# Two FFN passes: the int8-valued activations transposed by a crossbar DMA instead of by TensorE

## The edit

Each of t1 and t2 becomes one transposing DMA per tile from the SBUF tile of quantized values to another SBUF tile, issued by SyncE; in each of the two kinds a transfer waits for the one before it. The PSUM tiles for transposes go away, q2T gets a second buffer. The 1536 is now taken off by VectorE in place, before the transfer, with one instruction for q1 and one for q2. t1 of the next tile is issued earlier in the round, right behind its quantization, and t2 right behind its own.

```diff
--- before.py
+++ after.py
@@ -53,6 +53,9 @@
 
     def dma(self, sem, dst, src, waits=()):
         return self.queue("sync", lambda q: q.dma_start(dst, src), sem, 16, waits)
+
+    def dma_t(self, sem, dst, src, waits=()):
+        return self.queue("sync", lambda q: q.dma_start_transpose(dst, src), sem, 16, waits)
 
     def tok(self, sem):
         return (sem, self.count[sem])
...
@@ -339,14 +342,12 @@
                 hg = psb("_h", [128, F])
                 sqj = psb("_sqj", [128, 2048], BF16)
                 q2 = [psb(f"_q2{i}", [128, F], F16) for i in range(2)]
-                q2T = psb("_q2T", [128, F], F16)
+                q2T = [psb(f"_q2T{i}", [128, F], F16) for i in range(2)]
                 bnb = psb("_bnb", [128, 12])
                 cols = [psb(f"_col{i}", [128, 32]) for i in range(3)]
                 pm = [ph.enter_context(nc.psum_tensor(f"{name}_pm{i}", [128, 1024], F32))
                       for i in range(2)]
                 po = ph.enter_context(nc.psum_tensor(f"{name}_po", [128, 1024], F32))
-                pt = [ph.enter_context(nc.psum_tensor(f"{name}_pt{i}", [128, 1024], F16))
-                      for i in range(2)]
 
                 with nc.Block(name) as blk:
                     dma("sW", b1c[:], bass.AP(b1_in.tensor, 0, [[0, 128], [1, F]]), entry)
@@ -410,9 +411,11 @@
                             op0=ALU.max, op1=ALU.mult), waits=[mx])
                         s1 = put("vector", lambda v: v.reciprocal(col(j, S1), col(j, S1)),
                                  waits=[a])
-                        tj["q1"] = put("scalar", lambda s: s.activation(
+                        tj["q1s"] = put("scalar", lambda s: s.activation(
                             q1[:], xc[:], AF.Copy, scale=col(j, S1), bias=1536.0),
-                            waits=[s1, prev.get("t1")])
+                            waits=[s1, prev.get("q1T")])
+                        tj["q1"] = put("vector", lambda v: v.tensor_single_scalar(
+                            q1[:], q1[:], 1536.0, op=ALU.subtract), waits=[tj["q1s"]])
                         a = put("gpsimd", lambda g: g.tensor_scalar(
                             col(j, VV), col(j, VAR), 1.0 + EPS, EPS * EPS,
                             op0=ALU.mult, op1=ALU.add), waits=[tj["mv"]])
@@ -424,26 +427,13 @@
                         tj["c1"] = put("gpsimd", lambda g: g.tensor_tensor(
                             col(j, C1), col(j, C1), wM1[:], op=ALU.mult), waits=[a])
 
-                    def transp(src_fn, dst_fn, waits_pe, waits_act):
-                        i = pt_n[0] % 2
-                        pt_n[0] += 1
-                        for c in range(8):
-                            a = put("tensor", lambda t, c=c: t.transpose(
-                                pt[i][:, c * 128:(c + 1) * 128], src_fn(c), ident_h[:]),
-                                waits=(waits_pe + [pt_free[i]]) if c == 0 else [])
-                        ev = put("scalar", lambda s: s.activation(
-                            dst_fn(), pt[i][:], AF.Copy, bias=-1536.0),
-                            waits=[a] + waits_act)
-                        pt_free[i] = ev
-                        return a, ev
-
                     def t1(j):
                         if j >= NT:
                             return
                         prev2 = T[j - 2] if j >= 2 else {}
-                        T[j]["t1"], T[j]["q1T"] = transp(
-                            lambda c: q1[:, c * 128:(c + 1) * 128], lambda: q1T[j % 2][:],
-                            [T[j]["q1"]], [prev2.get("mm1")])
+                        T[j]["q1T"] = sch.dma_t(
+                            "sX1", q1T[j % 2][:].rearrange("p (k t) -> p k t", k=8), q1[:],
+                            [T[j]["q1"], prev2.get("mm1"), T[j - 1]["q1T"] if j else None])
 
                     def mm1(j, p):
                         tj = T[j]
@@ -505,7 +495,11 @@
                             tj["q2"] = put("vector", lambda v, sl=sl: v.tensor_scalar(
                                 q2[j % 2][:, sl], hg[:, sl], col(j, S2), 1536.0,
                                 op0=ALU.mult, op1=ALU.add),
-                                waits=[tj["s2"], prev2.get("t2")])
+                                waits=[tj["s2"], prev2.get("q2T")])
+                        tj["hfree"] = tj["q2"]
+                        tj["q2"] = put("vector", lambda v: v.tensor_single_scalar(
+                            q2[j % 2][:], q2[j % 2][:], 1536.0, op=ALU.subtract),
+                            waits=[tj["q2"]])
 
                     def scale2b(j):
                         tj = T[j]
@@ -523,12 +517,12 @@
                         tj["c2"] = put("gpsimd", lambda g: g.tensor_tensor(
                             col(j, C2), col(j, C2), wM2h[:], op=ALU.mult), waits=[a])
 
-                    def t2(j, g):
-                        prev = T[j - 1] if j >= 1 else {}
-                        T[j]["t2"], T[j]["q2T%d" % g] = transp(
-                            lambda c: q2[j % 2][:, g * 1024 + c * 128:g * 1024 + (c + 1) * 128],
-                            lambda: q2T[:, g * 1024:(g + 1) * 1024],
-                            [T[j]["q2"]], [prev.get("mm2")])
+                    def t2(j):
+                        prev2 = T[j - 2] if j >= 2 else {}
+                        T[j]["q2T"] = sch.dma_t(
+                            "sX2", q2T[j % 2][:].rearrange("p (k t) -> p k t", k=32),
+                            q2[j % 2][:],
+                            [T[j]["q2"], prev2.get("mm2"), T[j - 1]["q2T"] if j else None])
 
                     def mm2(j, g):
                         tj = T[j]
@@ -537,10 +531,10 @@
                             for n in range(2):
                                 a = put("tensor", lambda t, fc=fc, n=n: t.matmul(
                                     po[:, n * 512:(n + 1) * 512],
-                                    q2T[:, fc * 128:(fc + 1) * 128],
+                                    q2T[j % 2][:, fc * 128:(fc + 1) * 128],
                                     w2T[:, fc * D + n * 512:fc * D + (n + 1) * 512],
                                     start=(fc == 0), stop=(fc == 31)),
-                                    waits=[tj["q2T%d" % g], po_free[0] if g == 0 else None]
+                                    waits=[tj["q2T"], po_free[0] if g == 0 else None]
                                     if c == 0 and n == 0 else [])
                         tj["mm2"] = a
 
@@ -575,15 +569,13 @@
                             mm1(j, 1)
                             evict1(j, 1)
                         quant1(j + 1)
+                        t1(j + 1)
                         if cur:
                             square(j, 0)
                             gmax(j, 0)
                             mm1(j, 2)
                             evict1(j, 2)
                             gmax(j, 1)
-                        if pre:
-                            t2(j - 1, 0)
-                            t2(j - 1, 1)
                         if cur:
                             mm1(j, 3)
                             evict1(j, 3)
@@ -592,14 +584,12 @@
                             scale2(j)
                         if pre:
                             mm2(j - 1, 0)
-                            t2(j - 1, 2)
                             mm2(j - 1, 1)
-                            t2(j - 1, 3)
                             mm2(j - 1, 2)
-                        t1(j + 1)
                         if cur:
                             square(j, 1)
                             quant2(j)
+                            t2(j)
                             scale2b(j)
                         if pre:
                             mm2(j - 1, 3)
```

More of the change, by code:

```diff
@@ L102, in build_program @@
     xs2 = nc.dram_tensor("xs2", [B_core, S_seq, D], F32, kind="Internal").ap()
-    sch = Sched(nc, ["sC", "sW", "sLA", "sLB", "sOA", "sOB", "sT", "sV", "sS", "sG"]
+    sch = Sched(nc, ["sC", "sW", "sLA", "sLB", "sOA", "sOB", "sX1", "sX2", "sT", "sV", "sS", "sG"]
                 + [f"sR{i}" for i in range(24)])
```

## What the kernel has to compute

```python
def bitlinear(x, w, b):
    xq = act_quant(rmsnorm(x))     # q = clip(round(x * 127/max|x|), -128, 127), per token
    wq = weight_quant(w)           # ternary, one scale per matrix
    return einsum('bsd,fd->bsf', xq, wq) + b
def ffn(x):                        # D = 1024, F = 4096
    h = gelu(bitlinear(x, w1, b1), approximate=False)
    return bitlinear(h, w2, b2)
x = x + 0.5 * ffn(layernorm(x))
x = x + griffin(layernorm(x))      # two gate matmuls, a scan along the sequence
x = x + 0.5 * ffn(layernorm(x))
```

## The kernel as it stood

| | |
|---|---|
| time, median of 3 runs | 5083.19 us (5081.79 to 5087.07) |
| span of the profiled execution, slowest core | 5082.5 us (cores 5073.0 to 5082.5) |
| TensorE matmul busy | 4611.5 us, 91% |
| VectorE busy | 3042.1 us, 60% |
| ScalarE busy | 2487.5 us, 49% |
| chain that ended last: TensorE, ScalarE, VectorE, DMA | 82%, 7%, 3%, 1% |
| granted TensorE clock, 300 to 1900 us (first FFN pass) | 1.00 of full speed |
| DMA share in the same stretch | 0.09 to 0.10 |

### Profiler output for the unedited kernel

How to read it: one execution, slowest core, us unless ns; L and a number is a source line. 1 busy time by engine, 2 the same in 40 slices (tenths; PEclk the granted TensorE clock), 3 DMA queues, 4 the chain that set the end, 5 groups by cost and what they waited for, 6 DMA issues and landing times.

```text
span 5082.5 us, 73965 instructions; the slowest of 8 cores (5073.0 to 5082.5 us)
## 1 busy us (share of the span) xinstructions
PE 4611.5 (91%) x27783; PEld 2517.0 (50%) x27783; DVE 3042.1 (60%) x4014; ACT 2487.5 (49%) x2854; POOL 698.2 (14%) x1414
## 2 busy tenths in 40 slices
PE   2579999999999999988888886999999999999999
PEld 2434444444444444446666663444444444444444
DVE  5655555555555555547777775555555555555554
ACT  3444444444444444437777773444444444444443
POOL 0021111111111111100000001111111111111111
PEclk8789999999999999989999997999999999999999
DMA  7510001000000110011222211000110000011000
GB/s 233 166 54 34 34 34 42 34 34 34 34 34 34 39 37 34 34 50 67 84 90 88 89 67 62 34 34 34 41 35 34 34 34 34 34 37 39 34 34 26
DMA packets 69505, 261.79 MB, mean 52 GB/s; under 512 B 7048, under 2 KB 7200, under 8 KB 68896
## 3 DMA queue, kind: packets, MB, share of 16 engines
q1 hardware_dynamic: 69152, 257.07, 14.4%
HBM read 156.38 MB, written 100.66 MB: 51 GB/s over the span
## 4 chain that ended last, share of the span: by engine, by line
PE 82%; ACT 7%; DVE 3%; issue 2%; DMA 1%; ACTq 0%; DVEq 0%; POOL 0%; SPq 0%; POOLq 0%
PE f_po L538 35%; PE f_pm L454 30%; PE g_pg L724 10%; PE f_pt L431 5%; ACT f_h L472 2%; ACT f_q2T L434 2%; ACT g_xnB L692 1%; DVE g_xnT L709 1%; PE g_to L802 1%; PE g_ti L700 1%; ACT f_sqj L484 1%; DVE g_xg L808 0%; DMA f_b2c<-L_ffn_b 0%; ACT g_ar L731 0%; DVE f_col L405 0%
## 5 line engine op out<-in xcount | busy, mean ns | idle before, releaser
L538 PE MATMUL f_po<-w2T,f_q2T 128*128 128x512 fp8e4 x8192 | 1850.6, 379 | 91.6 <-ACT f_q2T L434 90.5
L454 PE MATMUL f_pm<-w1T,f_q1T 128*128 128x512 fp8e4 x8192 | 1817.7, 380 | 9.3 <-ACT f_q1T L434 9.3
L538 PEld LDWEIGHTS f_po<-w2T,f_q2T 128*128 128x128 f16 x8192 | 776.3, 98 | 997.2 <-issue 149.5
L454 PEld LDWEIGHTS f_pm<-w1T,f_q1T 128*128 128x128 f16 x8192 | 798.1, 98 | 952.0 <-issue 21.1
L472 ACT ACTIVATE f_h<-f_h 128x1024 f32<-128x1024 f32 x512 | 539.0, 1053 | 1050.8 <-DVE f_h L467 1048.0
L467 DVE SCALAR_TENSOR_TENSOR f_h<-f_pm,f_col,f_b1c 128x1024 f32<-128x1024 f32 x512 | 655.5, 1280 | 453.2 <-PE f_pm L454 450.7
L434 ACT ACTIVATE f_q2T<-f_pt 128x1024 f16<-128x1024 f16 x512 | 507.1, 1015 | 674.4 <-PE f_pt L431 674.4
L550 DVE SCALAR_TENSOR_TENSOR f_xb<-f_po,f_col,f_xb 128x1024 f32<-128x1024 f32 x128 | 164.3, 1284 | 1121.3 <-PE f_po L538 1079.3
L477 DVE TENSOR_REDUCE f_col<-f_h 128x1 f32<-128x1024 f32 x512 | 621.7, 1214 | 19.2 <-ACT f_h L472 3.9
L484 ACT ACTIVATE f_sqj<-f_h 128x2048 bf16<-128x2048 f32 x256 | 485.9, 1898 | 0.2
L431 PEld LDWEIGHTS f_pt<-ident_h,f_q 128*128 128x128 f16 x5120 | 329.4, 98 | 166.8 <-issue 46.5
(11 more groups left out here) (87 smaller groups left out, 2993.2 us busy)
## 6 DMA issues: line engine op xcount, KB each, us to landing
p_ring<-L_ffn_w SPq DMA_DIRECT2D x80, 512.0 KB, 6.4
f_xb<-L_attn_x SPq DMA_DIRECT2D x64, 512.0 KB, 4.0
xs<-f_xb SPq DMA_DIRECT2D x64, 512.0 KB, 2.9
g_xg<-xs SPq DMA_DIRECT2D x32, 1024.0 KB, 4.9
xs<-g_xg SPq DMA_DIRECT2D x32, 1024.0 KB, 4.0
f_xb<-xs SPq DMA_DIRECT2D x64, 512.0 KB, 3.9
y<-f_xb SPq DMA_DIRECT2D x64, 512.0 KB, 2.9
p_ring<-L_attn_Wa SPq DMA_DIRECT2D x8, 512.0 KB, 4.4
```

The costliest lines, as they stand in the source:

```text
L454: a = put("tensor", lambda t, k=k, hf=hf, o=o: t.matmul(pm[i][:, hf * 512:(hf + 1) * 512], q1T[j % 2][:, k * 128:(k + 1) * 128], w1T[:, o: ...
L538: a = put("tensor", lambda t, fc=fc, n=n: t.matmul(po[:, n * 512:(n + 1) * 512], q2T[:, fc * 128:(fc + 1) * 128], w2T[:, fc * D + n * 512: ...
```

## A guess before measuring

TensorE was taken to set the pace of the FFN passes: 5083 us, less 128 x 2.93 = 375 for transposes and copy waits, plus 15 for pass ends, gives 4723, rounded to 4715 for issue gaps; range 4660 to 5250.

## Measured

Change in run time: -6.7%.

The changed kernel takes 4753.74 us (median of 3 runs, 4729.31 to 5037.19) against 5083.19 us; the ratio is 0.9327, 95% interval 0.9285 to 0.9369. Some executions, of the kernel before too, take some per cent longer with a lower granted clock on the cores of one die, as that of 5037.19 us; ratios here are of executions without that. In the profiled run six cores need 4694 to 4699 us and cores 6 and 7 about 4750, and TensorE's granted clock (the share of full speed that it is allowed) was 0.81 on those two in the scan stage (2100 to 2850 us) and 0.91 on the six.

The account below looks back on a forecast made before the run.

Parts of the forecast that it names:

- the sum: Whole kernel: 5083 - 375 + 15 = 4723 us, rounded down to 4715 for issue gaps.
- The transposes' term: FFN passes, TensorE: 40 transposes per tile, 0.89 us for sixteen and three times 0.45, leave the chain, 2.24 us in all.
- The wait for the copy: FFN passes: TensorE's wait for ScalarE's copy of a transposed block, 0.69 us per tile, goes away.
- ScalarE off the chain: FFN passes: ScalarE's copies leave too, but off the chain; the forecast credits no time for them.
- The transfer: Layer 2's 1024 KB transposing transfer: some 18 us left, may run at little more than a quarter of 4.9 us plain-load rate.
- The strongest other side: FFN transfers: crossbar at an eighth of plain rate, 49 us per tile, TensorE waits every tile, 7425 us; slower had 0.31.
- The rival: The same slow-crossbar case for the FFN transfers, 49 us per tile and 7425 us; slower had 0.31.
- The ends of the passes: Last tile of each FFN pass: no matmuls to hide its transfer, 15 us added for both.
- issue gaps: TensorE in the FFN passes: gaps that go with the transposes, for which 4723 was rounded down to 4715 us.
- the two subtractions: VectorE in the FFN passes: at most about 3.4 us per tile, on an engine busy 60% of the time.

## Looking back

### Why the prediction was right

Faster was forecast, at 4715 us within 4660 to 5250. The time was 4753.74 us, and 4696 us on the cores that were not held back in the scan stage. The mechanism held; two small terms of the sum did not, and they are told below.

**The cause.** TensorE set the pace of both FFN passes, and the change takes 40 transposes per tile, and a wait for ScalarE's copy of the transposed block, out of its queue. A tile fell from 30.71 to 27.63 us, the time of its 128 matmuls alone; 128 tiles give 394 us, and an undisturbed core fell from 5077 to 4696 us. With the 40 transposes alone put back on TensorE, as work on a constant block, a core took 4973 us: 277 us of the 381 are the transposes, 73%.

**The transposes' term.** It was sized at 2.24 us per tile, 287 us, from the times for which they held the chain, and measured 277. Had it been taken from the busy time of the transposes' row (370.2 us), it would have come out a third too high: the rows of neighbouring groups overlap, and eight transposes that are 0.61 us long in the timeline before hold the chain for 0.45.

**The wait for the copy.** It was sized at 0.69 us per tile, 88 us; the trace before has 90.5 us of it. With transposes, copies and the handover put back (matmuls that wait for the copies again), and VectorE's layer-1 subtraction, at which that engine stalled, left out, a core took 5091 us: 118 us more than with the transposes alone, of which 100 us are this wait; the other 18 us were not traced. The new order of issue, the second buffer and the transfers, taken together, gave none of the gain: that kernel keeps all three and takes 1.0023 times the time before. What each is worth alone was not measured.

**ScalarE off the chain.** With its five copies per tile alone put back, 650 us of work, a core took 4696 us, as without them. Its relief is worth nothing here; only the point at which TensorE waited for it was.

**The transfer.** Some 18 us were thought to be left for layer 2's transfer, 1024 KB, and a plain load of that size lands in 4.9 us; 16.85 us were left and it took 6.7, so TensorE waited 4.5 us in the whole run. That it would fit was an assumption when it was forecast, and in that the result was lucky: no row showed a transposing transfer. That the room is what counts was shown by doing the transfer four times in a row: 26.8 us do not fit, TensorE waited 718 us, and the kernel took 1.10 times the time before the change.

**The strongest other side** was that the crossbar, which transposes on the way, runs at an eighth of the plain rate, 49 us per tile. The two transfers of a tile take 3.1 + 6.7 = 9.8 us one after the other. The Trainium skill, "VectorE: DVE Perf Modes", the section on three transpose paths, gives 1309 ns for one 128x128 block; the trace does not support multiplying it by 40, since 32 blocks in one transfer landed in 6.7 us, 0.21 us each. The rival had 0.31 of the chances, for want of any row that showed such a transfer.

**The ends of the passes** were put at 15 us for both, because the last tile's transfer would have no matmuls to hide it. That step was wrong: layer 2 of the tile before hides most of it. TensorE waited 2.2 us at the end of a pass, 4.4 in all, and the matmuls behind the first of these waits took 15.66 instead of 13.98 us at a granted clock of 0.75; twice 2.19 and 1.68 is an estimate of 8 us. The remainder between 128 x 3.08 = 394 us and the 381 measured is 13 us, and that it is near 15 is luck. On the other side the sum allowed 8 us for issue gaps that go with the transposes; the tile fell by 3.08 us and not by the 2.93 counted, 19 us in all, and no run divides these.

**What the sum left out** is a lower clock outside the FFN passes. Undisturbed cores ended 19 us under the forecast; the median is 39 us over it. In the run that gave it two cores had a granted clock of 0.81 instead of 0.91 in the scan stage and took about 52 us longer in it (828 against 776 us from its first gate matmul to its last, and 778 before the change). The change does not touch that stage, and no run here shows why the clock was lower.

**VectorE.** At most 3.4 us per tile were allowed for the two subtractions; they took 1.23 + 0.43 = 1.66 us. That they cost nothing depends on TensorE no longer waiting for ScalarE's copies: with transposes, copies and that wait put back, the layer-1 subtraction, through a stall of 1.40 us in VectorE's queue, raised TensorE's wait from 0.69 to 1.91 us per tile and the time to 5249 us on a core; leaving it out gave back 158 us.

### What to carry to other kernels

When TensorE runs without gaps, size the removal of a piece of its work by how long that piece holds the chain, and give no credit for relief of an engine that is not on it. A transposing DMA can take that work if the time between the last write of its source and the first use of its result is longer than the transfer; read that room from the timeline first. Here the result also got one buffer more, which was not tested alone. An instruction moved to an engine with idle time still stands in its queue: look at what comes behind it, and who waits for that.

### What the runs showed of the hardware

- One transposing DMA of 128x4096 f16 values (1024 KB) from SBUF to SBUF landed in 6.7 us, one of 128x1024 in 3.1 us; plain transfers of 1024 KB between SBUF and device memory took 4.0 to 4.9 us before the change and 4.0 to 5.6 us on the same core of the changed kernel. 1024 KB in 6.7 us are 156 GB/s with the start included. The Trainium skill, "Advanced Engine Details and Errata", the section on the X-bar transpose, calls such transfers as fast as regular ones; here it took 1.2 to 1.7 times as long as a plain one in the same kernel, and the measurement decides. With four such transfers in a row per tile, in the stretch from 1570 to 1580 us, the DMA engines were 0.93 busy and moved 190 GB/s, where the plain traffic of the FFN passes before moved 34 GB/s at a share of 0.10.
- SyncE is held for 4.8 us by the issue of the large transposing DMA and 1.24 us by that of the small one, against 0.33 us by a plain one; the store behind it can start a little later, which cost TensorE nothing here. Each 128x128 block more adds 0.15 us to the issue ((4.83 - 1.24) / 24) and as much to the landing ((6.7 - 3.1) / 24); whether the issue sets the rate of the transfer, no run here shows.
- Subtracting a constant from f16 in place took VectorE 1.23 us for 4096 columns, while quantizing the same 4096 columns from f32 to f16, in four instructions, took 2.74 us.
- Behind a wait of 9.78 us TensorE's granted clock was 0.63 in the mean of the next 7 us, between its levels of 1.2 and 2.4 GHz, and behind the 2.19 us at the end of a pass 0.75 in the next 6.7 us; with waits of 1.91 us in every tile, when the transposes, copies and handover were put back, it stayed at 1.00 (mean of 300 to 2300 us).
